# One hand-loaded activation table set for the whole kernel, with inverse roots begun as exp of a logarithm

**Profile.** One profiled execution on the slowest core, in us unless ns is written; L12 is line 12 of the kernel. 1 busy time (PEld: TensorE's weight loads), 2 busy tenths in 40 slices (PEclk: granted clock), 3 DMA queues, 4 the chain that ended last, 5 costly groups with the idle time before them and its releaser, 6 DMA issues.

```text
span 121.6 us, 2445 instructions; the slowest of 8 cores (119.8 to 121.6 us)
## 1 busy us (share of the span) xinstructions
PE 107.5 (88%) x921; PEld 84.2 (69%) x921; DVE 83.0 (68%) x194; ACT 72.0 (59%) x116; POOL 71.9 (59%) x61
## 2 busy tenths in 40 slices
PE   0099989999999997999996999959969999999990
PEld 0099865768898885676664677758447788988870
DVE  2799415899766836797875675796894899990022
ACT  2980747597196799999699599997452000302000
POOL 8995034489999799229699999989970000000000
PEclk9999999999999999999999999999985999999999
DMA  3999999999997999994394919597300000000011
GB/s 88 157 310 310 323 327 325 246 288 257 297 300 156 275 324 247 325 320 160 63 238 122 243 36 317 66 317 224 122 3 0 0 5 0 0 0 0 0 43 43
DMA packets 13255, 20.92 MB, mean 172 GB/s; under 512 B 1542, under 2 KB 4870, under 8 KB 13244
## 3 DMA queue, kind: packets, MB, share of 16 engines
q1 hardware_dynamic: 13088, 20.62, 59.9%
q10 hardware_dynamic: 156, 0.14, 0.4%
HBM read 20.50 MB, written 0.26 MB: 171 GB/s over the span
## 4 chain that ended last, share of the span: by engine, by line
PE 78%; DVE 11%; ACT 5%; issue 4%; ACTq 1%
PE ps L1536 10%; PE ps L362 9%; PE ps L364 9%; PE ps L363 9%; PE ps L1219 7%; PE ps L1298 5%; PE ps L1358 3%; PE ps L1328 3%; PE ps L1391 3%; PE ps L1119 3%; PE ps L1198 3%; DVE w_lo L978 2%; PE ps L1138 2%; PE ps L1142 2%; PE ps L1180 2%
## 5 line engine op out<-in xcount | busy, mean ns | idle before, releaser
L488 POOL TENSOR_TENSOR wq_lo<-wq_raw,wq_hi 128x512 fp32r<-128x512 f32 x10 | 15.1, 1524 | 9.7 <-ACT wq_hi L602 9.7
L362 PE MATMUL ps<-wq_hi,h_lo 128*128 128x512 f32 x36 | 15.6, 434 | 0.1
L364 PE MATMUL ps<-wq_hi,h_hi 128*128 128x512 f32 x36 | 14.2, 394 | 0.0
L1219 PE MATMUL ps<-silu_pad 128*128 128x128 f32 x46 | 8.7, 369 | 6.1 <-DVE silu_pad L793 6.1
L363 PE MATMUL ps<-wq_lo,h_hi 128*128 128x512 f32 x36 | 14.1, 391 | 0.0
L1219 PEld LDWEIGHTS ps<-silu_pad 128*128 128x128 f32 x46 | 8.2, 277 | 6.5 <-DVE silu_pad L793 6.1
L1536 PE MATMUL ps<-w,hid_t 128*128 128x256 f32 x56 | 12.4, 379 | 0.0
L697 ACT ACTIVATE probs<-ps 128x512 f32<-128x512 f32 (+1 forms) x16 | 11.0, 703 | 2.0 <-PE ps L1334 1.9
L1536 PEld LDWEIGHTS ps<-w,hid_t 128*128 128x128 f32 x56 | 10.5, 190 | 1.3
L939 DVE CUSTOM_DVE_ANT_0 masked<-ps,mask_late 128x512 bf16<-128x512 f32 x16 | 10.7, 688 | 0.6 <-PE ps L1298 0.5
L743 ACT ACTIVATE hid_t<-ps 128x512 f32<-128x512 f32 (+1 forms) x4 | 2.1, 543 | 14.9 <-PE ps L1522 14.9
(11 more groups left out here) (164 smaller groups left out, 274.2 us busy)
## 6 DMA issues: line engine op xcount, KB each, us to landing
wm<-in_wmod SPq DMA_DIRECT2D x4, 1024.0 KB, 8.4
w<-in_w1t SPq DMA_DIRECT2D x3, 1024.0 KB, 7.0
w<-in_w2t SPq DMA_DIRECT2D x3, 1024.0 KB, 6.5
wm<-in_wmod SPq DMA_DIRECT2D x4, 512.0 KB, 9.0
wq_raw<-in_qkv_w SPq DMA_DIRECT2D x2, 1024.0 KB, 12.3
xk<-in_x_keys SPq DMA_DIRECT2D x4, 256.0 KB, 5.1
wq_raw<-in_qkv_w SPq DMA_DIRECT2D x4, 256.0 KB, 9.0
ow<-in_out_w SPq DMA_DIRECT2D x1, 1024.0 KB, 10.8
```

Of the source, the lines that this page charges most:

```text
L362: eng.matmul(out_ap, l_lo, r_hi, start=k == 0, stop=False, skip_group_check=True)
L364: mm = eng.matmul(out_ap, l_hi, r_hi, start=False, stop=k == len(lhs) - 1, skip_group_check=True)
L488: pool.tensor_tensor(wq_lo[:, n, k, :], wq_raw[:, n, k, :], wq_hi[:, n, k, :].bitcast(F32), ALU.subtract).then_inc(s_wql_pool, 1)
L1219: pe.matmul(ps[:, bank, 0:KB * STRIP], silu_cols, silu_cols, start=True, stop=True)
```

**Timings so far.**

| what | value |
|---|---|
| time, median of 3 runs | 124.37 us (122.78 to 132.41) |
| span of the profiled execution, slowest core (core 2) | 121.6 us |
| span of the other cores | 119.8 to 120.9 us |
| busy: PE, VectorE, ScalarE, GpSimd | 88%, 68%, 59%, 59% |
| chain that ended last, by engine | PE 78%, DVE 11%, ACT 5%, issue 4%, ACTq 1% |
| DMA issues of ScalarE on core 2: selectors, bias rows | from 0.73 for 0.40 us, from 1.43 for 0.78 us |
| GpSimd memset L466 on core 2 | from 2.99 for 0.85 us |
| first statistics L817 on cores 0 to 7 | from 8.47 to 8.49 us, for 2.47 us |
| table loads of ScalarE on core 2 | 1.28 us each, from 2.24, 3.76, 55.00 and 79.44 us |
| 36 warming matmuls L1219 | 7.12 us on core 2, 5.66 us on core 0 |
| first L1119, then first transpose L1233 | 13.12 and 14.47 us on core 2, 11.67 and 13.24 us on core 0 |

**Reference program.**

```python
def _layernorm(x, axis=-1, eps=1e-05):
    m = jnp.mean(x, axis=axis, keepdims=True)
    v = jnp.var(x, axis=axis, keepdims=True)
    return (x - m) / jnp.sqrt(v + eps)
...
    mod = (_silu(L0_c) @ L0_wmod).reshape(L0_c.shape[0], 6, 1, -1)
    sa, ca, ga, sb, cb, gb = (mod[:, 0], mod[:, 1], mod[:, 2], mod[:, 3], mod[:, 4], mod[:, 5])
    ga = (2 * (ga >= 0) - 1) * jnp.maximum(jnp.abs(ga), 0.25)
    gb = (2 * (gb >= 0) - 1) * jnp.maximum(jnp.abs(gb), 0.25)
    h = _layernorm(x, axis=-1) * (1 + ca) + sa
    x = x + ga * _L0_attn_ref(h, L0_attn_qkv_w, L0_attn_qkv_b, L0_attn_out_w, L0_attn_out_b)
    h = _layernorm(x, axis=-1) * (1 + cb) + sb
    x = x + gb * _L0_ffn_ref(h, L0_ffn_c1_w, L0_ffn_c2_w, L0_ffn_w1, L0_ffn_w2t)
    return x
```

**Patch.** A table set that holds both exp and natural log is loaded by hand, right after ScalarE's first DMA issue and ahead of its wait for the cleared bias rows and of the two bias DMA issues. The inverse root is begun on ScalarE as exp(-0.5 ln(var + eps)), with a scale of 2^-40 inside the logarithm and a shift of -20 ln 2 in the exponent, and VectorE's reciprocal is gone; its one Newton step stays. The three dummy activations are gone.

```diff
@@ act @@
             act.dma_start(selectors_sb[:, :], selectors).then_inc(s_sel, 16)
+            act.preload_act_table_set("natural_log_exp_and_others")
             act.wait_ge(s_bias_clear, 1)
             for strip in range(2):
                 act.dma_start(bias_raw[strip * STRIP:strip * STRIP + 3, :], qkv_b.rearrange("(r n) -> r n", r=3)
...
             act.activation(silu_c[:, 1, :], silu_c[:, 0, :], ACT.Exp, scale=-1.0).then_inc(s_silu_e, 1)
 
-            act.wait_ge(s_factors, 1)
-            act.activation(first_root[:, :], eps_sb[:, :], ACT.Sqrt)
-
             act.wait_ge(s_pads, 1)
...
-            act.wait_ge(s_var, 1)
-            act.activation(moments[:, :, 2], moments[:, :, 1], ACT.Sqrt, bias=eps_sb[:, :]).then_inc(s_std, 1)
+            def first_inverse_roots(m, n):
+
+                act.wait_ge(s_factors, 1)
+                act.wait_ge(s_var, n)
+                act.activation(m[..., 2], m[..., 1], ACT.Ln, scale=LOG_SCALE, bias=root_consts[:, 0:1]).then_inc(s_log, 1)
+                act.wait_ge(s_log, n)
+                act.activation(m[..., 3], m[..., 2], ACT.Exp, scale=-0.5, bias=root_consts[:, 1:2]).then_inc(s_root, 1)
+
+            first_inverse_roots(moments[:, :, :], 1)
...
                     weigh(1, range(2, KB))
-
-                    act.activation(silu_c[:, 1, :], silu_c[:, 0, :], ACT.Exp, scale=-1.0)
...
             w1_high(5)
-
-            act.activation(moments[:, 1, 2:3], moments[:, 1, 1:2], ACT.Sqrt)
             for i in range(6, 13):
                 w1_high(i)
             copy_mod_row(STEPS[CB])
-            act.wait_ge(s_var, 2)
-            act.activation(moments[:, 0, 2:3], moments[:, 0, 1:2], ACT.Sqrt, bias=eps_sb[:, :]).then_inc(s_std, 1)
+            first_inverse_roots(moments[:, 0:1, :], 2)
@@ dve @@
-            dve.memset(eps_sb[:, :], EPS)
+            dve.memset(root_consts[:, 0:1], EPS * LOG_SCALE)
+            dve.memset(root_consts[:, 1:2], ROOT_SHIFT)
...
-                mean, var, std, r, r2, minus_half = (m[..., c] for c in range(6))
-                dve.tensor_scalar(minus_half, var, EPS, -0.5, ALU.add, ALU.mult)
-                dve.wait_ge(s_std, n)
-                link(dve.reciprocal(r, std))
+                var, r, r2, minus_half = (m[..., c] for c in (1, 3, 2, 5))
+                link(dve.tensor_scalar(minus_half, var, EPS, -0.5, ALU.add, ALU.mult))
+                dve.wait_ge(s_root, n)
```

More of the change, by code:

```diff
@@ L52 @@
 EPS = 1e-5
+LOG_SCALE = 2.0 ** -40
+ROOT_SHIFT = -20.0 * float(np.log(2.0))
 MASK = -66504.0
@@ L98, in adaln_block @@
         stats = sb("stats", [P, TB, 6])
-        eps_sb = sb("eps_sb", [P, 1])
-        first_root = sb("first_root", [P, 1])
+        root_consts = sb("root_consts", [P, 2])
         moments = sb("moments", [P, TB, 6])
@@ L283, in adaln_block @@
         s_var = sem("variances")
-        s_std = sem("variance_roots")
+        s_log = sem("variance_logarithms")
+        s_root = sem("first_inverse_roots")
         s_shift = sem("mean_times_root_ready")
```

**Outcome.** The edit cost 1.7% of the run time.

The changed kernel took 126.31 us (median of 5 runs, 124.84 to 127.69) against 124.09 us for the kernel before (5 runs). The ratio is 1.0174, with a 95% interval of 1.0096 to 1.0252: slower, though whether by over 2% is not settled, and it rests on two of the five runs. In every run the time is 1.8 us above the span of its slowest core, so a span of 124.5 us is a time of 126.3 us.

The account below looks back on a forecast made before the run. TensorE was taken to carry most of the chain that ended last. Head minus 0.9, roots plus 0.3, mid-kernel loads minus 0.3 gave minus 0.9 us: 123.4 us, range 121.7 to 125.0.

Parts of the forecast that it names:

- the gain at the head: Start of kernel: warming matmuls 1.45 us sooner on core 0, then waiting for normalized x; gain roughly 1.2 us, entered as minus 0.9.
- The earlier exp: Head, ScalarE: exp begins near 3.3 us, about 0.25 us sooner; the add precedes the memset, silu and warming matmuls about 1.7 us sooner.
- the later root: First norm, at the head: the root's extra time, to be taken off the gain of roughly 1.2 us.
- Each root: Both norms: a second activation, 0.28 to 0.3 us, replaces a 0.16 us reciprocal and handover; 0.15 us more, twice, plus 0.3.
- The loads that go in mid-kernel: Table loads with dummies at 55 and 79 us, where TensorE or VectorE sets the pace; removal saves 0.3 us together.
- The strongest way to slower: Head: bias rows landing at 8.4 us put the norm about 1.2 us back on every core; 125.2 us in all.

**Why the prediction was wrong.**

**Main cause of the measured outcome.** The step that failed is the gain at the head: that TensorE's earlier start would be worth about 1.2 us and that the wait for the normalized x behind it would cost nothing. TensorE got its first work 1.75 us sooner and ran out of it before the normalized x came. Where the clock held, this gained nothing: the norm and not the warming matmuls sets when the first matmul of the QKV projection can come. It came at 18.8 us on cores with the early and with the late start alike, and at 17.4 us only where the statistics of the norm began early too. On some cores TensorE's granted clock then fell to half, 1.2 of 2.4 GHz, for 3 to 7 us, and the slowest core sets the time. In the changed kernel core 4 had the clock at 0.51 from 16 to 20 us and 0.64 from 20 to 24 us, and reached its first QKV matmul at 20.7 instead of 18.8 us. A core that fell at the head alone ended at 122.1 us; the two that were also at half clock for about 7 us between 83 and 98 us ended at 124.5 us. Cores in the same run with a full clock ended at 118.6 to 120.1 us.

The runs that show it: in four profiles of kernels with the early table load, 9 of 14 cores with an early start and late statistics fell to half clock at the head, and none of the 13 that started at 6.07 us. With TensorE alone held back to its old start and all else left as changed, no core fell there, and the kernel took 126.31 us on a chip where the changed kernel took 127.32 and the kernel before 126.04 us. With the table load put back in its old place the ratio was 0.9976 (0.9902 to 1.0051, from three of twelve runs) on one chip, with a median 0.6 us over the kernel before where the changed kernel's was 2.2 over it, and on another chip the median was 0.3 us over. With the warming matmuls of the kernel before cut from 18 calls (of two matmuls each) to 10 the same fall appeared on one core of eight, and the ratio was 1.0068 (1.0011 to 1.0125). With the changed kernel's warming calls raised from 18 to 26 it appeared on none.

The Trainium skill, "TensorE: Matmul & The Clock Gate", section "What's actually happening", says that the array has two rates, 1.2 GHz when idle and 2.4 GHz when busy. At the head the trace agrees in its levels, 0.50 and 1.00 of full speed. From about 100 us on some cores on two of three chips show another, 0.81; there the measurement decides.

Point by point:

- *The earlier exp lets the add in before the memset, and silu and the warming matmuls come 1.7 us sooner.* Right on 5 of 8 cores (4.33 against 6.07 us). Exp came as early as 2.65 us, sooner than the 3.3 forecast, as the bias DMA issues did not wait for the load. On two cores it waited for the input c until 3.5 us; these and a third, where the add lasted until the memset ended, started TensorE at 6.07 us as before.
- *The gain from this stops at about 1.2 us, where the norm takes over.* This is the step that failed, in two ways. The 1.2 us were not there: cores of the kernel before whose transposes came at 13.24 and 14.27 us both had their first QKV matmul at 18.57 us, its slowest core, with transposes at 14.47 us, at 18.76 us, and with only the load made early and the clock held it came at 18.57 to 18.60 us. And the wait for the normalized x, put at no cost, had one, because TensorE idling there was followed by half clock: the first QKV matmul came 1.6 us later than on a core started at 6.07 us on core 0 and 1.9 us on core 4, worth about 2 us at the end of the kernel. Where the norm came early too, the gain was real: 118.6 us on two cores. The sum also takes the later root off the 1.2 us to enter 0.9, and then adds 0.3 us for the roots again; at most 0.3 us hangs on this.
- *Each root costs 0.15 us more.* Nearly right: with the statistics at 8.5 us as before, the transposes come at 13.5 instead of 13.24 us, 0.25 us at the first root; at the second it is 0.21 us (0.73 against 0.52). On cores with full clock the whole is about 0.2 us (119.8 before, 120.0 with the load put back late).
- *The loads that go in mid-kernel are worth 0.3 us.* Not seen. On single cores with full clock and the old start the first matmul of the output projection came at 80.03 us against 79.80 before; ScalarE's busy time fell from 72.0 to 67.9 us on the slowest core, with no gain in time.
- *The strongest way to slower, bias DMAs issued 1.2 us later.* It did not happen; that the kernel came out slower does not bear it out. They were issued at 1.43 us as before, beside the running table load, and no core's statistics began later than about 8.5 us.

That the time is that of the slowest core is what turned this into a loss: the median core went only from 120.7 to 121.6 us. Still open are why a given core falls and another with as long an idle stretch does not (9 of 14 did), whether a fall at the head makes the later stretches of half clock longer, what makes those, and where the 0.3 to 0.6 us come from that remain in the medians with the load late.

For the table load, the Trainium skill, "ScalarE: Activation LUTs", section "What ACT_TABLE_LOAD costs", gives 1283 ns and a drain of about 1380 ns. The trace agrees with the first (1.28 us); the second isn't there: in the kernel before a load from 2.24 us for 1.28 us is followed by exp at 3.54 us, and the load at 3.76 us stands 0.02 us behind the end of exp. The measurement decides, and a load is priced at 1.3 us here.

**What to carry to other kernels.**

Before a head start on one engine is given a value, compare cores of the kernel as it is that differ in just that: here the warming matmuls ended over 1 us apart and the first QKV matmul did not move. Warming work of a fixed count is tuned to one start and one end. Whoever moves its start has to move its count too, or better tie its end to what TensorE waits for next. And a gain at the head is to be followed on every core down to the next wait: ask not only how much of it is kept, but what the engine does while the rest is waited away.

**What the runs showed of the hardware.**

- A VectorE add of 4 columns of float32 can take as long as the GpSimd memset beside it: 1.83 us beside one of 1.81 us, 1.78 us beside one of 1.64 us. One that began at 2.91 us ended at 3.85 us, with a shorter memset (2.99 to 3.84 us); one that began at 3.63 us took 0.23 us. On one core an add that began at 3.03 us ended only with the next memset, at 5.61 us. So moving the request from 3.77 to 2.9 us was worth 1.75 us on one core and nothing on another; a request at 5.69 us, on the heels of the memset, lasted as long as the next.
- Idle stretches of TensorE of 0.89 to 1.55 us ahead of the first transposes were followed by half the clock on nine cores; at 0.93 and 1.44 us on two others, and at 0.21 to 0.67 us on three, they were not.
- DMA issues of ScalarE's queue went out at 1.43 us while a table load ran on the engine from 1.19 to 2.47 us.
- Half clock for 3 to 4 us between 88 and 94 us stood on six of eight cores of the kernel before. No run here was made to explain it.
- On two of three chips the clock of some cores went to 0.81 at about 100 us and stayed there to the end, also in kernels with no fall at the head. The kernel before took 126.0 to 126.9 us there against 124.1 us. None of the four cores of one run that had fallen at the head was at 0.81. No run here was made to explain it.
